# Graph attention layer: attention weights also in a PSUM bank, read from there by VectorE

## The edit

ScalarE computes the exponential of a set twice: first into columns 0 to 71 of PSUM bank 6, and then, as before, into the logit columns of the rows in SBUF. VectorE's multiply takes the weights from bank 6. The first exponential waits until all six multiplies of the set before are done (`s_weigh`), and each multiply waits for both exponentials of its set (`s_exp` counts to 2 a set). The small product `o2` that had bank 6 goes to the free half of bank 4.

```diff
+            def weights3(o, n):
+
+                return bank[6][:, 0:4 * GT].rearrange("p (t h) -> p t h", h=4)[:, o:o + n, :]
...
                     if s:
-                        e.wait_ge(s_exp, s)
+                        e.wait_ge(s_exp, 2 * s)
                     e.scalar_tensor_tensor(out=zl[:, 0:m, :], in0=zt[:, 0:m, :], scalar=0.2, in1=zt[:, 0:m, :], op0=ALU.mult,
                                            op1=ALU.max).then_inc(s_logit, 1)
...
                             m = rv3[:, o:o + n, 0:128].rearrange("p g (h c) -> p g h c", h=4)
-                            e.wait_ge(s_exp, g + 1)
-                            e.tensor_tensor(m, m, rv3[:, o:o + n, 128:132].unsqueeze(3).broadcast_to([P, n, 4, 32]),
+                            e.wait_ge(s_exp, 2 * g + 2)
+                            e.tensor_tensor(m, m, weights3(k, n).unsqueeze(3).broadcast_to([P, n, 4, 32]),
                                             ALU.mult).then_inc(s_weigh, 1)
...
-                            e.activation(o2T[:, 0:nb, :], bank[6][:, 0:nb * SL].rearrange("p (b q) -> p b q", b=nb),
+                            e.activation(o2T[:, 0:nb, :], bank[4][:, 2 * P:2 * P + nb * SL].rearrange("p (b q) -> p b q", b=nb),
                                          ACT.Copy).then_inc(s_o2T, 1)
                         if 0 <= f < NS and k == 15:
                             e.wait_ge(s_logit, LOG3 * f + 3)
+                            if f:
+                                e.wait_ge(s_weigh, -(-GT // CH) * f)
+                            e.activation(weights3(0, tiles(f)), zl[:, 0:tiles(f), :], ACT.Exp, bias=0.0,
+                                         scale=1.0).then_inc(s_exp, 1)
                             e.activation(rows3(f, tiles(f))[:, :, 128:132], zl[:, 0:tiles(f), :], ACT.Exp, bias=0.0,
                                          scale=1.0).then_inc(s_exp, 1)
...
-                                m = e.matmul(bank[6][:, i * SL:(i + 1) * SL], oh2[0:SL, f % 4, i * P:(i + 1) * P],
+                                m = e.matmul(bank[4][:, 2 * P + i * SL:2 * P + (i + 1) * SL], oh2[0:SL, f % 4, i * P:(i + 1) * P],
                                              ident[0:SL, 0:SL], start=True, stop=True)
```

## What the kernel has to compute

```python
h = (x @ W).reshape(N, H, C)
logits = a_src[src] + a_dst[dst]
logits = jnp.where(logits > 0, logits, NEG_SLOPE * logits)
seg_max = jax.ops.segment_max(logits, dst, num_segments=N)
e = jnp.exp(logits - seg_max[dst])
denom = jax.ops.segment_sum(e, dst, num_segments=N)
alpha = e / (denom[dst] + EPS)
msgs = h[src] * alpha[:, :, None]
out = jax.ops.segment_sum(msgs, dst, num_segments=N)
```

## Baseline

| | |
|---|---|
| time, median of 3 | 6771.06 us |
| profiled execution | 6777.06 us, span 6771.8 us |
| busy over the span | TensorE 75%, VectorE 40%, ScalarE 31%, GpSimd 46% |
| layer 3 | from about 4362 us (its first gather) to the end |
| last gather starts | 6695.1 us |
| 5800 to 6200 us: busy of 400 us | TensorE 188.77, VectorE 144.48, ScalarE 63.73, GpSimd 262.27 |
| the multiply, L1350, 4800 to 6750 us | 547 ns each, 465 records |
| VectorE 128x512 with an operand in PSUM, L935 (layer 1) | 688 ns each |
| VectorE 126x512 with an operand in PSUM, L1205 | 692 ns each |

### Its profile

The page is one execution under the profiler, slowest core; times in us unless marked ns, Lnnn a source line. Parts: engine busy times, 40 slices in busy tenths (PEclk is TensorE's granted clock), DMA queues, the critical chain, the costliest instruction groups (busy, mean ns, idle before and its releaser), DMA issues.

```text
span 6771.8 us, 77062 instructions
## 1 busy us (share of the span) xinstructions
PE 5104.0 (75%) x25981; PEld 3968.6 (59%) x25981; DVE 2729.4 (40%) x10134; ACT 2115.3 (31%) x4022; POOL 3098.7 (46%) x3244
## 2 busy tenths in 40 slices
PE   6999999789999999999998999714454444444445
PEld 4777777556666666666666999713444433444444
DVE  7777777422222222222223444313333333333335
ACT  5777777322222222222222455301111111111112
POOL 0000000266666666666663000266666666666663
PEclk8999999899999999999998999856666666666667
DMA  3323233355556566666554777522222222222221
GB/s 136 127 119 127 120 127 126 138 178 180 177 179 185 176 179 181 182 176 183 178 180 124 228 234 235 155 47 48 50 48 48 49 48 48 50 46 49 48 49 29
DMA packets 479413, 844.34 MB, mean 125 GB/s; under 512 B 73764, under 2 KB 301652, under 8 KB 467508
## 3 DMA queue, kind: packets, MB, share of 16 engines
q1 hardware_dynamic: 335956, 509.23, 22.7%
q0 software_dynamic: 128960, 320.44, 17.6%
q10 hardware_dynamic: 14112, 9.74, 0.5%
HBM read 683.93 MB, written 155.18 MB: 124 GB/s over the span
## 4 chain that ended last, share of the span: by engine, by line
PE 59%; another core or an unknown queue 18%; issue 10%; DVE 10%; ACT 2%; DMA 0%; ACTq 0%; SPq 0%; DVEq 0%
PE bank L979 13%; PE bank L966 10%; PE bank L671 9%; PE bank L1145 8%; PE bank L1455 4%; PE bank L655 3%; PE bank L540 3%; DVE ring L1350 2%; PE bank L1419 1%; DVE ring L935 1%; PE bank L1448 1%; PE bank L906 1%; DVE top L1209 0%; PE bank L903 0%
## 5 line engine op out<-in xcount | busy, mean ns | idle before, releaser
L494 POOL DMA_INDIRECT ring<-ptab,src x1612 | 1529.7, 949 | 2109.9 <-DMA ptab<-pO 1285.0
L494 POOL DMA_INDIRECT ring<-htab,src x1612 | 1560.3, 968 | 787.1 <-issue 447.9
L979 PE MATMUL bank<-ring,oh 128*126 128x384 f32 x3224 | 1262.5, 502 | 19.7 <-issue 19.3
L1455 PE MATMUL bank<-ring,oh 128*126 128x132 f32 x3224 | 703.4, 369 | 719.5 <-issue 409.8
L935 DVE TENSOR_TENSOR ring<-bank,ring 128x512 f32<-128x512 f32 x806 | 544.5, 688 | 1719.3 <-remote 786.5
L1455 PEld LDWEIGHTS bank<-ring,oh 128*126 128x126 f32 x3224 | 607.4, 262 | 797.2 <-issue 437.0
L966 PE MATMUL bank<-w1e,ea 128*128 128x256 f32 x3224 | 873.1, 393 | 168.5 <-DVE ring L935 107.4
L966 PEld LDWEIGHTS bank<-w1e,ea 128*128 128x128 f32 x3224 | 626.6, 197 | 467.7 <-issue 203.3
L949 ACT ACTIVATE ring<-ring 128x1024 f32<-128x1024 f32 x403 | 425.5, 1056 | 1300.9 <-DVE ring L935 867.1
L979 PEld LDWEIGHTS bank<-ring,oh 128*126 128x126 f32 x3224 | 607.6, 194 | 269.8 <-issue 59.0
L1145 PE MATMUL bank<-yhl,adj 128*126 128x256 f32 x4410 | 567.8, 287 | 11.8 <-DVE yhl L1036 11.8
(11 more groups left out here) (258 smaller groups left out, 5124.3 us busy)
## 6 DMA issues: line engine op xcount, KB each, us to landing
ring<-ea_r SPq DMA_DIRECT2D x403, 256.0 KB
ea<-ea_t SPq DMA_DIRECT2D x403, 256.0 KB
adjb<-atab SPq DMA_DIRECT2D x180, 535.5 KB, 4.7
atab<-ring SPq DMA_DIRECT2D x45, 1543.5 KB, 5.3
atab<-at SPq DMA_DIRECT2D x45, 1543.5 KB, 5.2
adjb<-atab SPq DMA_DIRECT2D x90, 472.5 KB, 4.2
ring<-ptab,src POOLq DMA_INDIRECT x1612
ring<-htab,src POOLq DMA_INDIRECT x1612
```

Of the source, the lines that this page charges most:

```text
L494: return e.indirect_dma_start(o, None, table, bass.IndirectOffsetOnAxis(ap=src[:, t:t + 1], axis=0))
L979: e.matmul(SUM[s % 2][0:SL, 0:384], slots_of(s, i), rv1[:, t // G % NR1, t % G, :], start=i == 0, stop=t == END[s]).then_inc(s_sum1, 1)
L1455: e.matmul(SUM[g % 2][0:SL, 0:HROW], slots_of(g, k), rv3[:, t % (NRING * G), :], start=k == 0, stop=t == END[g]).then_inc(s_sum3, 1)
```

## Expected

The prediction took layer 3's compute chain, about 26 us per set of 18 tiles, as the limit. It put 25 us for the second exponential and its wait on 6771 us, giving 6796 us, between 6762 and 6835 us.

## Timing with the edit

Change in run time: +0.52%.

The changed kernel takes 6801.68 us (median of 8 runs, 6794.04 to 6811.1) against 6767.57 us before (8 runs, 6758.78 to 6775.06): ratio 1.0052, 95% interval 1.0041 to 1.0062, 34 us slower. Its profiled execution took 6800.48 us, span 6795.6 us. Layer 3, from the first gather to the end of the span, goes from 2409.4 us (4362.4 to 6771.8) to 2435.0 us (4360.6 to 6795.6). The ratios are those on record; a quotient of two medians can differ from them in the fourth decimal.

The account below looks back on a forecast made before the run.

Parts of the forecast that it names:

- the 25 us: Layer 3, ScalarE: a second exponential of 263 ns in each of 90 sets, waiting for the multiplies, adds 25 us.
- the operand in PSUM: VectorE's multiply at L1350, 547 ns: the same speed expected with an operand from PSUM.
- 0.6 us in half of the 90 sets: Where two multiplies run back to back, the second comes 0.6 us later; with half of the sets so, 27 us.
- The chain over the engines: Layer 3's compute chain over TensorE, VectorE and ScalarE, about 26 us per 18-tile set, sets the pace, not the gathers.
- The rival: Multiplies with two SBUF operands hold up GpSimd's descriptor work and the chain; without that 6735 us; chance of faster 0.17.

## Looking back

### Why the prediction came out right, and where its reasons failed

The forecast was 6796 us, slower, in a range of 6762 to 6835 us; the kernel took 6801.68 us, 34 us more than before. The direction and the size held, the size by luck: the 25 us were put on ScalarE's second exponential and its wait, which together measured 2.6 us (the wait alone, added to the kernel before, 11.7 us), and the operand in PSUM, priced at nothing, was worth 37.5 us.

**The main cause is the PSUM operand of VectorE's multiply.** With the two exponentials and the new wait kept and only that operand read from SBUF again, the kernel took 6770.26 us where the changed kernel took 6807.74 us in the same session and the kernel before 6767.68 us: ratios 1.0009 and 1.0064. Layer 3 of the profiled executions agrees: with the operand in PSUM it takes 2435.0 to 2445.8 us (four executions), with SBUF 2405.4 to 2409.4 us (three), in all sessions where the kernel before takes 6761 to 6768 us. The forecast had reasoned that VectorE takes as long with an operand in PSUM, so nothing would change. The duration was right (542 ns against 547 ns), the conclusion was wrong. This is the step that failed: an operand's place was priced by the instruction's own duration alone, at 0 us instead of 37.5 us.

**The second exponential and its wait were over-priced.** They were given about 25 us, from 0.6 us in half of the 90 sets. Both together, without the PSUM operand, have a ratio of 1.0009 (0.9999 to 1.0020), 2.6 us between medians. Nor was 0.6 us the right wait. In 48 sets the table of the exponential is loaded behind the wait for the multiplies, 1.28 us, and VectorE idled up to 1.82 us ahead of a multiply, 61.5 us in all against 0.3 us before. The forecast had not seen the table load. Yet even this exposed time is mostly not on the path: the kernel before with that wait alone idled 56.4 us ahead of its multiplies and took 11.7 us more (6773.2 against 6761.49 us), and the changed kernel with the table load put ahead of the wait idled 10.9 us and took 6809.62 us, no less than the changed kernel. The Trainium skill, page "ScalarE: Activation LUTs", section "What ACT_TABLE_LOAD costs", gives 1283 ns for the load and about 1380 ns more for a drain. The trace agrees on the 1283 ns; near 6725 us of the changed kernel the load started 0.07 us after the multiply ended and the exponential 0.02 us after the load, so the second part does not show here.

**The chain over the engines does set the pace, but not every microsecond on it counts.** The forecast took the chain, not the gathers, for the limit, and that held: the gathers got shorter (up to 1067 ns instead of 1607 ns) and the kernel still got slower. That a delay anywhere on the chain goes onto the total did not hold, as the 56 to 61 us of new idle time show.

**The rival was right on GpSimd and wrong on the time.** It held that two SBUF operands of the multiply hold up the gathers, and that without them the time could fall to 6735 us. Two SBUF operands do hold up the gathers: GpSimd was busy 1560.3 us with the gathers of layer 3 before and 1525.0 us after, and with the operand back in SBUF the longest is 1627 ns again. The 35 us went into longer waits of GpSimd, 842.3 us instead of 787.1 us ahead of its gathers. The Trainium skill, page "SBUF — State Buffer", section "Who interferes with whom", has a VectorE instruction with two SBUF inputs contend with GpSimd instructions that read SBUF, which this agrees with. A gather here is of that kind, as it reads its row numbers (`src`) from SBUF. The same section infers that such a VectorE instruction leaves descriptor generation alone; no run here separates the two, as every gather that got longer both reads SBUF and generates descriptors.

**Where the time lies, as far as the profiles tell.** In the pair that differs in the operand alone, the profiled executions differ by 42.3 us: 10.5 us ahead of layer 3, where the two kernels are the same, and 31.8 us in layer 3 (2438.1 us against 2406.3 us). VectorE's waits for TensorE move from the end of a set (387.5 us with the operand in SBUF, 104.6 us with PSUM, ahead of adding the logits) to its start (317.1 us and 710.9 us, ahead of adding `away`). In the timeline near 5624 us TensorE comes out of 8 us of idleness there, and the matmuls of the set's front run at a granted clock of 0.50 (1.2 GHz). With the operand in SBUF the clock is 0.50 after such a wait too, but sums run then. Over layer 3 the four groups of front matmuls are busy 61.2 us longer with PSUM, the sums 12.4 us less. That is enough to hold the 31.8 us, but it is an account read from profiles, not shown by a run that changes the clock alone, and the slower session below speaks against its being the whole of it.

**What stays open.** Why the place of VectorE's operand moves these waits isn't settled; no run separates the read of PSUM itself from the shorter gathers that come with it. Nor is the loss the same everywhere: in a session where the kernel before took 6815.37 us, the kernel with the exponential into the rows first took 6819.3 us reading PSUM and 6823.34 us reading SBUF, so the PSUM operand cost nothing there. Some 20 us of that session's extra time lie ahead of layer 3, in code that is the same everywhere, and what made it slower is not known. In it the SBUF kernel too had long waits at the start of a set (648.8 us ahead of adding `away`). Its front matmuls, though, were busy only 430.6 us and its layer 3 took 2451.4 us, while the PSUM kernel beside it had 484.5 us and 2428.1 us. These are single executions, the first among the slowest of its runs and the second the fastest of its own, but in them the slower front does not go with the longer layer. Weights in turn in two PSUM banks, read from there, were not tried.

### What to carry to other kernels

Price a changed operand not only by the instruction's own duration but by what it does to the engines beside it: here the multiply was as fast, the gathers were faster and the kernel was 37.5 us slower than with the operand in SBUF. When an activation gets another wait, look in the trace what the table load ahead of it waits for: here 1.28 us that were hidden became idle time. And run the changed kernel itself in every session with its edits: in a session without it, putting the exponential into the rows first looked like a cure (ratio 1.0008), and beside it that edit gave nothing back (1.0064 for both).

### What the runs showed of the hardware that was not expected

- While gathers run, readers of TensorE's results can start long after the matmul's recorded end: 9.1 us after (L1447 to L1241) and 8.6 us after (L1419 to L1383), in the kernel with the operand in SBUF near 5600 us and in the changed kernel near 5615 us. In the kernel before, in the timeline from 6715 to 6742 us, after the last gather, the longest such idle time is 1.68 us. What holds the readers up is not known. Around the wait of 8.05 us that ends at 5799.25 us in the kernel before, from 5780 to 5805 us, the trace has no packet of the two instruction queues, so a load of instructions does not explain that one.
- A VectorE multiply with both operands in SBUF lengthens some of the gathers issued by GpSimd to as much as 1.6 us (median 0.94 us); with one operand in PSUM the longest is 1.07 to 1.14 us.
- The kernel before took 6761 to 6815 us as the median of a session, and the PSUM operand cost 37.5 us where it took 6767.68 us and nothing where it took 6815.37 us.
- At a granted clock of 0.50 eight matmuls of the set's front took 2.07 us, at 1.00 1.14 us.
